# A decoder layer in one launch: the quantised rows of the feed-forward are turned as two-byte whole numbers

### What is the reference?

```python
def _dynamic_quant(x, inv_smooth):
    xs = x.astype(jnp.float32) * inv_smooth
    scale = jnp.maximum(jnp.max(jnp.abs(xs), axis=-1, keepdims=True) / 127.0, 1e-08)
    return jnp.clip(jnp.round(xs / scale), -127.0, 127.0), scale

x_flat = x.reshape(-1, 1024).astype(jnp.bfloat16)
qg, sg = _dynamic_quant(x_flat, inv_gate)
qu, su = _dynamic_quant(x_flat, inv_up)
gate_out = (qg @ w_gate.T) * sg * s_wgate        # 1024 -> 512
up_out = (qu @ w_up.T) * su * s_wup              # 1024 -> 512
inter = jnp.clip(silu(gate_out) * up_out, -10, 10).astype(jnp.bfloat16)
qi, si = _dynamic_quant(inter, inv_inter)
out = (qi @ w_down.T) * si * s_wdown             # 512 -> 1024
```

### What does the change do?

The three rounded arrays are copied by VectorE as bf16 with `MAGIC` taken off, whole numbers of at most 127, into new arrays `qgb`, `qub` and `qib`. TensorE turns these with a bf16 unit matrix, into the bf16 view of the same PSUM bank, and ScalarE's drain is a plain copy. VectorE's new passes over gate and up stand in its list behind the sums of the step (`quantised`), that over the inner rows right behind their rounding (in `scales`); the one over the first tile of up stands in step 128.

```diff
+        ident_b, qib = sb("ident_b", [P, P], BF16), sb("qib", [P, FF], BF16)
+        qgb, qub = sb("qgb", [P, DM], BF16, at=start["kr0"] + CH), sb("qub", [P, DM], BF16, at=start["pT0"] + 2 * CH)
...
+        def halves(ap):
+            return ap.bitcast(BF16)
...
                         for j in range(4):
-                            last = nc.tensor.transpose(dst[:, P * j:P * j + P], src[:, SEQ * k + P * j:SEQ * k + P * j + P], ident[:])
+                            last = nc.tensor.transpose(halves(dst)[:, P * j:P * j + P], src[:, SEQ * k + P * j:SEQ * k + P * j + P], ident_b[:])
...
                 def turn_gate_rows(t):
                     pe.wait_ge(f_qg, t + 1)
-                    turn_tile([("tg", t, 0), ("tg", t, 1)], qg)
+                    if t == 0:
+                        pe.wait_ge(f_one, 1)
+                    turn_tile([("tg", t, 0), ("tg", t, 1)], qgb)
 
                 def turn_up_rows(t):
                     pe.wait_ge(f_qu, t + 1)
-                    turn_tile([("tu", t, 0), ("tu", t, 1)], qu)
+                    turn_tile([("tu", t, 0), ("tu", t, 1)], qub)
 
                 def turn_inner(t):
-                    pe.wait_ge(f_qi, 4 * t + 4)
-                    turn_tile([("ti", t)], qi)
+                    pe.wait_ge(f_qi, 5 * t + 5)
+                    turn_tile([("ti", t)], qib)
...
-                    nc.scalar.activation(dst, full(name).rearrange("p (a b) -> p a b", a=4), ACT.Copy,
-                                         bias=-MAGIC).then_inc(drained[bank_of(name)], 1)
+                    nc.scalar.copy(dst, halves(full(name))[:, 0:SEQ].rearrange("p (a b) -> p a b", a=4)).then_inc(drained[bank_of(name)], 1)
...
-                        rounded(qg[:], rg, f_ag, f_qg, t)
+                        rounded(qg[:], rg, f_ag, f_rg, t)
...
-                        rounded(qu[:], ru, f_au, f_qu, t)
+                        rounded(qu[:], ru, f_au, f_ru, t)
...
+                def whole_numbers(dst, src, done):
+                    nc.vector.tensor_scalar(dst[:], src[:], -MAGIC, None, ALU.add).then_inc(done, 1)
+
+                def quantised(n):
+                    t = tile_at(n, SCALE_G + 1)
+                    if t is not None:
+                        dve.wait_ge(f_rg, t + 1)
+                        if t:
+                            dve.wait_ge(filled, USE["tg", t - 1, 1] + 1)
+                        whole_numbers(qgb, qg, f_qg)
+                    t = tile_at(n, SCALE_U + 1)
+                    if t:
+                        up_numbers(t)
+
+                def up_numbers(t):
+                    dve.wait_ge(f_ru, t + 1)
+                    if t == 0:
+                        dve.wait_ge(filled, USE["av", N // 2 - 1, 1] + 1)
+                    else:
+                        dve.wait_ge(filled, USE["tu", t - 1, 1] + 1)
+                    whole_numbers(qub, qu, f_qu)
...
                         nc.vector.tensor_scalar(qi[:], qi[:], ri[:], MAGIC, ALU.mult, ALU.add).then_inc(f_qi, 1)
+                        dve.wait_ge(f_qi, 5 * t + 4)
+                        if t:
+                            dve.wait_ge(filled, USE["ti", t - 1] + 1)
+                        whole_numbers(qib, qi, f_qi)
...
                         values_low(n // 2 - 1)
+                        if n == N:
+                            up_numbers(0)
...
                             add_out(n - 2, i)
+                    quantised(n)
                     inner(n)
```

More of the change, by code:

```diff
@@ L318, in decoder_program @@
         sc_g, sc_u, sc_i = (sb(name, [P, 2], F32) for name in ("sc_g", "sc_u", "sc_i"))
+        ident_b, qib = sb("ident_b", [P, P], BF16), sb("qib", [P, FF], BF16)
+        qgb, qub = sb("qgb", [P, DM], BF16, at=start["kr0"] + CH), sb("qub", [P, DM], BF16, at=start["pT0"] + 2 * CH)
+        place["at"] = start["qib"] + 2 * FF
         magic, st3, mv3 = sb("magic", [P, 1], F32), sb("st3", [P, 2, 6], F32), sb("mv3", [P, 2], F32)
@@ L375, in decoder_program @@
         bc_ld, bs_ld = sem("bc_ld"), [sem(f"bs_ld{g}") for g in range(3)]
+        f_rg, f_ru, f_one = sem("f_rg"), sem("f_ru"), sem("f_one")
         x2_ld, rx_ld, out_st = sem("x2_ld"), sem("rx_ld"), [sem("out_st0"), sem("out_st1")]
@@ L1119, in rounded @@
                         act.wait_ge(f_magic, 1)
+                        if done is f_rg:
+                            nc.scalar.copy(ident_b[:], ident[:]).then_inc(f_one, 1)
                     nc.scalar.activation(src, src, ACT.Identity, bias=magic[:], scale=rec[:]).then_inc(done, 1)
@@ L1486, in scales @@
                         dve.wait_ge(f_xi, t + 1)
-                        largest(qi[:], amax_i, sc_i[:, t % 2:t % 2 + 1], ri, f_qi, 4 * t)
-                        dve.wait_ge(f_qi, 4 * t + 3)
+                        largest(qi[:], amax_i, sc_i[:, t % 2:t % 2 + 1], ri, f_qi, 5 * t)
+                        dve.wait_ge(f_qi, 5 * t + 3)
                         nc.vector.tensor_scalar(qi[:], qi[:], ri[:], MAGIC, ALU.mult, ALU.add).then_inc(f_qi, 1)
+                        dve.wait_ge(f_qi, 5 * t + 4)
+                        if t:
+                            dve.wait_ge(filled, USE["ti", t - 1] + 1)
+                        whole_numbers(qib, qi, f_qi)
                     t = tile_at(n, SCALE_U)
```

### What did one profiled run look like?

One profiled execution on the slowest core, in us unless ns is written; L12 is line 12 of the kernel. 1 busy time (PEld: TensorE's weight loads), 2 busy tenths in 40 slices (PEclk: granted clock), 3 DMA queues, 4 the chain that ended last, 5 costly groups with the idle time before them and its releaser, 6 DMA issues.

```text
span 2468.9 us, 36955 instructions
## 1 busy us (share of the span) xinstructions
PE 2407.5 (98%) x13080; PEld 2065.3 (84%) x13080; DVE 1733.1 (70%) x3603; ACT 1496.0 (61%) x3213; POOL 569.5 (23%) x476
## 2 busy tenths in 40 slices
PE   8999999999999999999999999999999999979998
PEld 6888888888888888888888888888888888868886
DVE  4566666756787776666777766666777777778786
ACT  5655556665666665655665565655665666646764
POOL 2211101220121222221121131311212111265452
PEclk9999999999999999999999999999999999999999
DMA  8344454444333245434323345236222333432233
GB/s 309 121 165 150 145 165 155 146 144 147 118 103 107 84 136 185 141 101 138 107 84 107 107 158 187 101 116 193 89 98 87 124 124 116 152 118 86 86 112 111
DMA packets 168981, 322.36 MB, mean 131 GB/s; under 512 B 20320, under 2 KB 78432, under 8 KB 166240
## 3 DMA queue, kind: packets, MB, share of 16 engines
q1 hardware_dynamic: 168800, 320.00, 38.6%
HBM read 250.74 MB, written 69.21 MB: 130 GB/s over the span
## 4 chain that ended last, share of the span: by engine, by line
PE 86%; DVE 6%; ACT 4%; issue 1%; DMA 1%; POOL 0%; SPq 0%; DVEq 0%; POOLq 0%
PE ps L739 27%; PE ps L605 10%; PE ps L759 8%; PE ps L622 5%; PE ps L825 5%; PE ps L589 5%; PE ps L713 3%; PE ps L673 3%; PE ps L676 3%; PE ps L675 3%; PE ps L674 3%; PE ps L677 2%; PE ps L799 2%; PE ps L703 2%; PE ps L779 2%
## 5 line engine op out<-in xcount | busy, mean ns | idle before, releaser
L739 PE MATMUL ps<-wvo,outT 128*128 128x512 f32 x3072 | 743.1, 396 | 11.0 <-DVE outT L1234 4.8
L739 PEld LDWEIGHTS ps<-wvo,outT 128*128 128x128 f32 x3072 | 570.0, 189 | 137.3 <-issue 16.9
L1356 DVE TENSOR_TENSOR y<-ps,y 128x512 f32<-128x512 f32 x512 | 334.4, 682 | 110.2 <-PE ps L739 105.6
L960 ACT ACTIVATE prob<-ps,nmax 128x512 f32<-128x512 f32 (+3 forms) x512 | 266.9, 525 | 175.2 <-DVE nmax L1281 166.7
L605 PE MATMUL ps<-cq,wabs 128*128 128x512 f32 x1152 | 292.0, 398 | 2.9 <-DVE outT L1234 1.9
L967 ACT ACTIVATE prob<-prob,rinv 128x512 f32<-128x512 f32 (+3 forms) x512 | 246.1, 552 | 57.4 <-DVE rinv L1533 57.4
L1649 POOL TENSOR_TENSOR r_turn<-r_turn,sin 128x512 f32<-128x512 f32 x64 | 82.3, 1286 | 850.7 <-ACT r_turn L939 850.7
L1281 DVE TENSOR_REDUCE nmax<-ps 128x1 f32<-128x512 f32 (+3 forms) x512 | 251.5, 491 | 17.5
L605 PEld LDWEIGHTS ps<-cq,wabs 128*128 128x128 f32 x1152 | 210.0, 188 | 45.5 <-issue 3.6
L759 PE MATMUL ps<-pT,kv 128*128 128x512 f32 (+1 forms) x1152 | 233.9, 356 | 4.6 <-DVE y L1356 4.6
L759 PEld LDWEIGHTS ps<-pT,kv 128*128 128x128 f32 x1152 | 196.5, 188 | 40.9 <-DVE y L1356 5.3
(11 more groups left out here) (174 smaller groups left out, 4546.6 us busy)
## 6 DMA issues: line engine op xcount, KB each, us to landing
wvo<-keep_o SPq DMA_DIRECT2D x192, 512.0 KB, 5.3
wabs<-keep_q SPq DMA_DIRECT2D x288, 192.0 KB, 2.5
keep_o<-wvo SPq DMA_DIRECT2D x64, 512.0 KB, 5.2
wv_raw<-wvp SPq DMA_DIRECT2D x16, 1152.0 KB, 6.8
keep_q<-wabs SPq DMA_DIRECT2D x96, 192.0 KB, 2.8
pw_raw<-wdm SPq DMA_DIRECT2D x30, 512.0 KB, 3.6
wq_raw<-wqp SPq DMA_DIRECT2D x32, 256.0 KB, 2.6
y<-x SPq DMA_DIRECT2D x4, 2048.0 KB, 11.3
```

Source lines behind the costliest of these rows:

```text
L739: last = nc.tensor.matmul(dst, outT[oi][:, p % 2, hh, P * i:P * i + P], wvo[wi][:, hh, SEQ * g:SEQ * g + SEQ], start=(hh == 0 and c == 0), ...
L960: nc.scalar.activation(prob[:, PCOL[i]:PCOL[i] + P * (i + 1)], ps[:, bk, c0:c0 + P * (i + 1)], ACT.Exp, bias=nmax[:, i:i + 1], accum_out=r ...
L1356: nc.vector.tensor_tensor(dst, full(name), dst, ALU.add).then_inc(drained[bank_of(name)], 1)
```

### How long did it take before?

| | |
|---|---|
| median of 3 runs | 2468.5 us (2466.99 to 2469.21) |
| profiled execution | 2470.88 us, span 2468.9 us |
| PE busy | 2407.5 us (98%) |
| PEld busy | 2065.3 us (84%) |
| DVE (VectorE) busy | 1733.1 us (70%) |
| ACT (ScalarE) busy | 1496.0 us (61%) |
| POOL (GpSimd) busy | 569.5 us (23%) |
| granted TensorE clock | 0.996 of full speed |
| chain that ended last | PE 86%, DVE 6%, ACT 4%, issue 1%, DMA 1% |

### What was predicted before the run?

In the last 260 us the chain of waits changes hands, through ScalarE and VectorE too, then TensorE alone after the last cross-attention. Costs of 8, 3 and 1 us against 9 us gained left +3 us: 2471.5 us, between 2461 and 2481.

### Faster or slower?

Run time stayed within half a per cent, up by 0.48%.

The changed kernel took 2480.17 us, the median of 5 runs (2478.95 to 2482.27), against 2468.44 us (5 runs, 2466.99 to 2469.21): 11.7 us slower, a ratio of 1.0048 with a 95% interval of 1.0035 to 1.0061. The profiled execution took 2482.27 us, with a span of 2480.5 us and a mean granted clock of 0.989; in the other four runs the clock was 0.991 to 0.993.

A forecast was written before the change was run, and what follows sets the result against it.

The forecast's parts named there:

- 8 us in the eight tiles beside cross-attention: Added VectorE passes make x1T late and TensorE's won time is lost: near 1 us per tile, 8 us over eight.
- 3 us in the crowded first tiles: Window where the first tiles start, VectorE busy 45.6 of 50 us: the new passes add about 3 us.
- 1 us at the hand-over behind the last cross-attention: Hand-over behind the last cross-attention: the new passes were to add 1 us.
- 9 us that TensorE would gain: Cheaper two-byte turns on the path: about 0.6 us in eight tiles beside cross-attention, 1.1 us in the last four.
- The delay beside cross-attention: Pass over qi waits for GpSimd, some 2 us, 1.3 us reaching the sum of o; x1T about 0.5 us late.
- One reading: VectorE's added passes per tile: about 1.8 us, from 0.43 us for the clip to two bytes over 128x512.
- The strongest other side: Passes find GpSimd idle and fill VectorE's gaps, TensorE keeps 0.6 to 1.1 us per tile: 2460 us; faster had 0.24.

### Why the prediction came out as it did

The kernel became 11.7 us slower (2480.17 us against 2468.44 us); I had forecast 3 us slower, 2471.5 us, with a range of 2461 to 2481 us. The sign was right, and the range held by 0.8 us, which is luck: the loss was four times the forecast, and the likeliest outcome by my chances, within 0.2% (0.40), didn't come; slower by more had 0.36.

**The main cause** is VectorE's new pass over `qi`, the quantised inner rows, at the place where it stands. In five of the 16 tiles it is issued just as GpSimd starts a 2.1 us product, and it ends 0.28 us behind the product: 2.01 us instead of 0.43 us. With that part of the change alone undone (no pass, the f32 turn of the inner rows) the kernel took 2469.21 us, no longer than before. With the pass left in and only moved one place later in VectorE's list it took 0.61 us beside cross-attention, and in the profiled execution 9.8 us came back in seven tiles, of which its meeting GpSimd at the new place later on ate 3.9 us. The median fell by 2.6 us, to 2477.54 us, so a part of the pass's price beyond the wait stays unexplained.

**At full clock the wait costs little.** In the four tiles that ran at full clock or nearly so in both (tiles 7 to 10, counted from 0) the pass waited in every one, and moving it gave back 2.8 us, 0.7 us a tile. In the three tiles ahead of these, where TensorE's clock fell, moving it gave back 7.0 us, though there the pass over `qi` waited in only one of them: the two later ones run late and the pass over `qg`, the gate rows, meets GpSimd instead.

```profile
2278.89 2.17 DVE L1484 TENSOR_SCALAR qgb<-qg 128x1024 bf16<-128x1024 f32 x1
2302.26 1.73 DVE L1484 TENSOR_SCALAR qgb<-qg 128x1024 bf16<-128x1024 f32 x1
```

**How a late VectorE turns into a slower TensorE.** The changed kernel, tile 4: the pass over `qi`, the statistics behind it, and what ScalarE and TensorE wait for (timeline; idle time before the instruction and its releaser in brackets).

```profile
2258.59 2.01 DVE L1484 TENSOR_SCALAR qib<-qi 128x512 bf16<-128x512 f32 x1
...
2262.16 1.29 DVE L1371 BATCH_NORM_STATS2 st<-y 128x6 f32<-128x512 f32 x2
...
2264.93 1.24 ACT L1086 ACTIVATE y<-y,shift,rstd 128x1024 f32<-128x1024 f32 x1 [1.53 <-POOL shift L1610]
...
2266.22 0.66 PE L776 MATMUL ps<-ident,y 128*128 128x128 f32 x4 [1.25 <-ACT y L1086]
2268.59 1.32 PE L796 MATMUL ps<-ident,lg 128*128 128x128 f32 x8 [1.71 <-ACT lg L1097]
```

The windows of the same kernel there (us, busy time of PE, PEld, DVE, ACT, POOL; clock, DMA share, GB/s):

```profile
2264.00:2268.00 4.00, 1.63 (x12) 0.92 (x10) 3.90 (x10) 3.04 (x3) 2.83 (x3) 1.00 0.39 126
2268.00:2272.00 4.00, 3.05 (x16) 2.68 (x17) 3.01 (x6) 2.53 (x5) 0.00 (x0) 0.66 0.01 5
2272.00:2276.00 4.00, 4.00 (x24) 4.00 (x25) 1.00 (x4) 1.62 (x3) 0.81 (x1) 0.50 0.01 2
2276.00:2280.00 4.00, 4.00 (x22) 3.40 (x22) 3.59 (x4) 1.87 (x2) 3.92 (x5) 0.98 0.02 4
```

And of the kernel before:

```profile
2264.00:2268.00 4.00, 3.18 (x20) 2.57 (x19) 2.34 (x8) 3.97 (x6) 1.08 (x1) 1.00 0.34 131
2268.00:2272.00 4.00, 3.44 (x32) 3.23 (x31) 2.73 (x8) 1.78 (x5) 0.00 (x0) 1.00 0.00 0
```

The statistics start 2.0 us later than before (2262.16 against 2260.20), the length of the pass; ScalarE waits 1.53 us for their result, and TensorE then for ScalarE, 1.25 and 1.71 us, where it had waited 0.82 us. TensorE was busy 1.63 of 4 us, against 3.18 before, and the granted clock fell to 0.50, which is the 1.2 GHz level. In tiles 4 and 5, which both had such a gap, the 16 small products of cross-attention took 3.65 us instead of 1.97 us, and in tile 5 the 12 of its scores took 2.59 us of the chain of waits instead of 1.43 us. Filling those gaps with turns whose results are thrown away held the clock at 1.00, and tiles 4 to 6 took 3.8 us less in the profiled execution; as a whole that kernel was slower than the change, 2484.44 us.

**Point by point.** I had put 12 us against 9 us: 8 us in the eight tiles beside cross-attention, 3 us in the crowded first tiles, 1 us at the hand-over behind the last cross-attention, against 9 us that TensorE would gain. Of the 8 us only some 0.5 us a tile were delay; the rest was TensorE's own gain of 0.6 us a tile, taken off again. So by my terms the passes by themselves cost about 8 us (4, 3 and 1), and about 4 us of gain are left, in the last four tiles.

**The steps that failed** are both of these, the first by 5 us and the second by 3 us of the 8.7 us that the forecast was off.

- The delay beside cross-attention was too small. With the passes alone and f32 turns the kernel took 2481.31 us, 13.0 us more than before and not 8. That the pass over `qi` would take some 2 us behind GpSimd was right; but I let that delay cost 0.5 us in every tile. In the profiled executions tiles 4 to 6 took 11.0 us more in the changed kernel (9.1 us with the passes alone), and tiles 7 to 10 were level (0.7 us). The fall of the clock to 1.2 GHz stood nowhere in my sum. The first tiles took 3.7 us more and the hand-over 1.9 us, near what I had said.
- The gain was too large. With the two-byte turns alone (values rounded to bf16 as they are, so not the kernel's result) the kernel took 2465.91 us: 2.4 us gained and not 9. On top of the passes they gained 1.1 us, 2481.31 to 2480.17 us, which the spread of the runs doesn't tell from nothing. One turn went as I had estimated, 58 ns where it had been 109 ns. The path was wrong: of 20 turns per tile, twelve come ahead of products that wait for VectorE's `sil` (the product of the gate and the up side) to free their bank, so in the last tiles a tile gained 0.5 us (13.2 to 12.7 us) and not 1.1; and beside cross-attention the turns alone already brought one tile at half clock, 3.2 us. With the passes in place VectorE sets the pace in the last tiles, and what the turns save becomes idle time of TensorE.

One reading was off as well and entered no sum: 0.43 us for 128x512 makes 2.15 us per tile by width, not 1.8 us. Away from GpSimd the pass over 128x1024 takes 0.68 us, which gives 1.79 us; I had the result right without a row for it.

**The strongest other side** was that the passes would find GpSimd idle and fill VectorE's gaps, at 2460 us. Even with no passes the time was 2465.91 us (ten runs, 2461.65 to 2468.49 us). The pass over `qu`, the up rows, did take its own length, 0.68 us, in all 16 tiles; that over `qg` took 0.68 us in tiles 7 to 10, but 2.17 and 1.73 us in the two slowed tiles and 1.88 and 1.87 us in two of the last ones, where it ran beside a GpSimd product.

**What stays open.** How much of the loss is the half clock. The kernel with the gaps filled gives 3.8 us in tiles 4 to 6, from one execution of each, and pays for the fillers. The other runs on record say that most of the loss isn't the clock: at a mean clock of 0.993, runs of the kernel before took 2471.4 to 2473.8 us and runs of the change 2479.0 to 2480.2 us, so some 7 us stay at an equal clock. Nor does any run separate the wait of the pass over `qi` from what the pass does to the order of VectorE's list in tiles 4 to 6; and how the gate and up passes would do with the inner pass gone and the clock held wasn't tried.

### What carries over to other kernels?

Before a pass is added to an engine's list, read in the timeline what the neighbour engine runs at that moment: here an elementwise pass of VectorE from SBUF, begun beside a GpSimd product, took what was left of the product and 0.3 to 0.6 us more, and its place in the list decided whether it took 0.6 or 2.0 us. A gain on the busiest engine is worth only the part that no other engine's wait takes over: ask for each removed piece which wait ends next behind it. And where TensorE has a gap in each period already, a microsecond or two added to it can cost its clock, and then everything on it, as in tiles 4 and 5 here.

### What did the runs show of the hardware?

- An elementwise instruction of VectorE that takes both inputs from SBUF waits for GpSimd's product as tensor_scalar with one does (2.27 us beside a product and 0.69 us without, against 2.01 and 0.43 us); one that reads one tile from PSUM does not (0.75 us in both), nor does a reduction over one SBUF tile (1.21 us over 128x1024 in both).
- A turn of 128x128 takes 58 ns of TensorE in two-byte form and 109 ns in f32, in rows of eight at full clock.
- Two-byte turns of the unit matrix hold the granted clock at 1.00 where without them it fell to 0.50. The Trainium skill, page "TensorE: Matmul & The Clock Gate", section "Part 4: PE-mode transpose", says that transposes don't count as work for the clock in the same way; in this run, with 20 and 24 of them in the gaps and TensorE's other work between, they did enough to hold it. Whether they would raise it no run shows.
- ScalarE drains a two-byte bank of 128x512 in 0.59 us and an f32 one in 0.60 us: the narrower read saves next to nothing.
